# Attention sums stored unturned and scaled by spread reciprocals at the load, with the zero fills issued early

## The edit

The sums of a head are copied to SBUF and stored as they lie, in a buffer of their own for even and odd heads. SyncE then waits for the store and reads the head's denominators back, spread over 128 partitions by 16 columns; in the next head but one (after its first step's mask) VectorE takes their reciprocals, and SyncE stores these. A block loads the sums by dimension and the reciprocals spread over 16 partitions each, and VectorE multiplies the two (128 x 1024). The transposes of the heads and those of T1, with their copies, are gone. The zero fills move from the last head to heads 4 and 8.

```diff
 # SyncE, heads
-def store_att(it):
-    wait(sp, "att_sb", 2 * it + 2)
-    sp.dma_start(dst[...], att).then_inc(s_["att_out"], 16)
+def store_sums(m):
+    wait(sp, "o_sb", m + 1)
+    sp.dma_start(sums_dram[m], O_sb[:, m % 2]).then_inc(s_["o_out"], 16)
+def load_denominators(m):
+    wait(sp, "o_out", 16 * (m + 1))
+    if m >= 2:
+        wait(sp, "rd_sb", m - 1)
+    for c in range(QC):
+        src = sums_dram[m, STRIP * c + HD:STRIP * c + HD + 1, :].rearrange("o (p f) -> (o p) f", f=S // P)
+        sp.dma_start(den[c * STRIP:(c + 1) * STRIP, m % 2], src).then_inc(s_["den_in"], 16)
+def store_reciprocals(m):
+    wait(sp, "rd_sb", m + 1)
+    sp.dma_start(rden_dram[m].rearrange("(p f) -> p f", p=P), rden[:, m % 2]).then_inc(s_["rd_out"], 16)
 ...
     load_halves(sp, K_st, Q_st, halves_dram, n + 1, 1 - par, s_[f"stk{1 - par}"])
-if par == 0 and not first:
-    store_att(it - 1)
+if n in (4, 8):
+    first_block["fill"](sp, n // 4 - 1)
 ...
+if n >= 2:
+    store_reciprocals(n - 2)
+if n >= 1:
+    store_sums(n - 1)
+    load_denominators(n - 1)
 ...
-store_att(NPAIR - 1)
+store_sums(B * H - 1)
 # VectorE, heads
-def normalise(m, par):
-    wait(dve, "oT_ps", m + 1)
-    nc.vector.reciprocal(rden, oT[:, :, :, HD]).then_inc(s_["rden_sb"], 1)
-    nc.vector.tensor_tensor(dst, oT[:, :, :, 0:HD], rden..., ALU.mult).then_inc(s_["att_sb"], 1)
+def invert(m):
+    wait(dve, "den_in", 16 * QC * (m + 1))
+    if m >= 2:
+        wait(dve, "rd_out", 16 * (m - 1))
+    nc.vector.reciprocal(rden[:, m % 2], den[:, m % 2]).then_inc(s_["rd_sb"], 1)
 ...
-if s == 5 and not (first and par == 0):
-    normalise(n - 1, 1 - par)
+if s == 0 and n >= 2:
+    invert(n - 2)
 # TensorE, heads
-def transposes(m, par):
-    wait(pe, "o_sb", m + 1)
-    for j in range(CT):
-        i = nc.tensor.transpose(ps[:, ACC + par, j * P:(j + 1) * P], O_sb[:, j * P:(j + 1) * P], ident[:, :])
-    i.then_inc(s_["oT_ps"], 1)
 # last head, block 0: T1 at steps 7 to 10 gone, scale at step 9 on VectorE, Y at steps 10 and 11
 # blocks
+ORDER = [("DN", 0)] + ... ("RD", 0) behind ("CA", 0)
+# DN: SyncE waits for the last sums' store and loads the last denominators
+# RD: VectorE takes the last two heads' reciprocals, SyncE stores them
-uses = {"T1": (T1, T1 + 1), ...}
+uses = {"T1": (), ...}
+def load_sums(sp, m):
+    need(sp, r_ps, turn[(m - 1, Y + 1)] + 1 if m else 0)
+    if m == 4:
+        sp.wait_ge(*after["scaled"])
+    b, c = divmod(m, QC)
+    for k in range(KD):
+        heads = slice(b * H + k * (H // KD), b * H + (k + 1) * (H // KD))
+        sp.dma_start(aT[:, k], sums_dram[heads, STRIP * c:STRIP * c + HD, :]).then_inc(a_in, 16)
+        src = rden_dram[heads, c * CH:(c + 1) * CH].unsqueeze(1).to_broadcast([H // KD, HD, CH])
+        sp.dma_start(scale_in[:, k], src).then_inc(a_in, 16)
+def scale(dve, r):       # at T1's place in ORDER
+    dve.wait_ge(a_in, 64 * (r + 1))
+    nc.vector.tensor_tensor(aT, aT, scale_in, ALU.mult).then_inc(at_sb, 1)
 # ScalarE, first Silu behind the heads
-act.wait_ge(*att_stored)
+act.wait_ge(*after["read"])       # the last sums are stored
```

More of the change, by code:

```diff
@@ L78, in emit @@
         attn_dram = dram("attn_dram", [T, D])
+        sums_dram = dram("sums_dram", [B * H, P, CH])
+        rden_dram = dram("rden_dram", [B * H, S])
         halves_dram = nc.dram_tensor("halves_dram", [4, B * H, HD, 2, S], F32, kind="Internal").ap()
@@ L87, in emit @@
         late_keys = prologue(**common)
-        layer(**common, attend=attention, late_keys=late_keys)
+        layer(**common, attend=attention, by_rows=True, late_keys=late_keys, sums_dram=sums_dram, rden_dram=rden_dram)
         flags = small[:, FLAGS:FLAGS + B * H // 2 + 1].bitcast(I32)
@@ L97, in emit @@
             prologue_shifted(**common)
-            layer(**common, attend=attention_shifted)
+            layer(**common, attend=attention_shifted, by_rows=False, sums_dram=None, rden_dram=None)
 def carve(t, at, *shape):
@@ L450, in prologue, with attention @@
     return late_keys
-def attention(nc, sem, ident, xT, V_all, decay, small, w_qk, w_unit, K_st, Q_st, work, ps, attn_dram, halves_dram, first_block, late_keys, **_):
+def attention(nc, sem, ident, xT, V_all, decay, small, w_qk, w_unit, K_st, Q_st, work, ps, halves_dram, first_block, late_keys, sums_dram, rden_dram, **_):
     probs = carve(work, 0, 3, S)
     Vg = carve(work, 10240, 2, KT, STRIP)
-    O_sb = carve(work, 11264, CH)
-    att = carve(work, 11776, KT, 2 * HD)
+    O_sb = carve(work, 11264, 2, CH)
     split = carve(work, 12288, 2, CH)
@@ L461, in attention @@
     wide = wide_mask(small)
-    rden = carve(small, 256, CT, QC)
+    den = carve(small, 256, 2, S // P)
+    rden = carve(small, 288, 2, S // P)
     bound = carve(small, 928, 2)
@@ L469, in attention @@
     ACC = 6
-    names = ("vg w proj_ps proj_free prep_link prep_sb sc_ps masked exp_done pv_done o_sb oT_ps rden_sb att_sb far_read far_sq far_sb").split()
+    names = ("vg w proj_ps proj_free prep_link prep_sb sc_ps masked exp_done pv_done o_sb rd_sb far_read far_sq far_sb").split()
     s_ = {n: sem("a_" + n) for n in names}
-    s_.update(att_out=sem("a_att_out"), stk0=sem("a_stk0"), stk1=sem("a_stk1"), out0=sem("a_out0"), out1=sem("a_out1"))
+    s_.update(o_out=sem("a_o_out"), den_in=sem("a_den_in"), rd_out=sem("a_rd_out"), stk0=sem("a_stk0"), stk1=sem("a_stk1"), out0=sem("a_out0"), out1=sem("a_out1"))
     bd_all, bd_link, flag = sem("a_bd_all"), sem("a_bd_link"), sem("a_flag")
@@ L545, in _ @@
         def _(sp):
-            def store_att(it):
-                wait(sp, "att_sb", 2 * it + 2)
-                dst = attn_dram.rearrange("(b t p) (u d) -> b u p t d", b=B, p=P, d=2 * HD)
-                sp.dma_start(dst[bass.ds(it // (H // 2), 1), bass.ds(it % (H // 2), 1)].rearrange("b u p t d -> p (b u t) d"), att).then_inc(s_["att_out"], 16)
+            def store_sums(m):
[11 more added lines that the diff above has]
+                sp.dma_start(rden_dram[m].rearrange("(p f) -> p f", p=P), rden[:, m % 2]).then_inc(s_["rd_out"], 16)
             def pair(it, prep, first, last, third):
@@ L565, in pair @@
                         load_halves(sp, K_st, Q_st, halves_dram, n + 1, 1 - par, s_[f"stk{1 - par}"])
-                    if par == 0 and not first:
-                        store_att(it - 1)
+                    if n in (4, 8):
+                        first_block["fill"](sp, n // 4 - 1)
                     if end:
-                        wait(sp, "att_out", 16 * H // 2)
+                        wait(sp, "o_out", 16 * H)
+                        wait(sp, "rd_out", 16 * H)
                         wait(sp, "w", NPAIR - PPU)
@@ L573, in pair @@
                         first_block["sync"](sp)
+                    if n >= 2:
[3 more added lines that the diff above has]
+                        load_denominators(n - 1)
+                    if end:
                         wait(sp, "sc_ps", n * NHALF)
@@ L588, in _ @@
             first_block["gpsimd_start"](pool)
-            prime(pool, "vg", "w", "att_out", "stk0", "stk1", "out0", "out1", "far_sq", "far_sb")
+            prime(pool, "vg", "w", "o_out", "den_in", "rd_out", "stk0", "stk1", "out0", "out1", "far_sq", "far_sb")
             def values(m, par):
@@ L634, in _ @@
             first_block["vector_start"](dve)
-            prime(dve, *"proj_free prep_link prep_sb masked o_sb rden_sb att_sb far_read".split())
+            prime(dve, *"proj_free prep_link prep_sb masked o_sb rd_sb far_read".split())
             def mask(turn, n, s, kt):
@@ L672, in copy_sums @@
                 wait(dve, "pv_done", (m + 1) * NSTEP)
-                nc.vector.tensor_copy(O_sb, ps[:, ACC + par]).then_inc(s_["o_sb"], 1)
-            def normalise(m, par):
-                wait(dve, "oT_ps", m + 1)
-                oT = ps[:, ACC + par].rearrange("p (j c d) -> p j c d", j=CT, c=QC)
-                nc.vector.reciprocal(rden, oT[:, :, :, HD]).then_inc(s_["rden_sb"], 1)
[L679 to L684, removed]
+                if m >= 2:
+                    wait(dve, "o_out", 16 * (m - 1))
+                nc.vector.tensor_copy(O_sb[:, par], ps[:, ACC + par]).then_inc(s_["o_sb"], 1)
+            def invert(m):
+                wait(dve, "den_in", 16 * QC * (m + 1))
+                if m >= 2:
+                    wait(dve, "rd_out", 16 * (m - 1))
+                nc.vector.reciprocal(rden[:, m % 2], den[:, m % 2]).then_inc(s_["rd_sb"], 1)
             def set_flag():
@@ L710, in pair @@
                                 set_flag()
+                            if s == 9:
+                                first_block["scale"](dve, 0)
+                            if s == 12:
                                 first_block["constants"](dve)
-                            if s == 11:
                                 first_block["first_statistics"](dve, 0)
-                            if s == 12:
+                            if s == 13:
                                 first_block["first_norm"](dve, 0)
```

(106 more changed lines are left out.)

## What the kernel has to compute

```python
x = L0_attn_x                                    # (2, 2048, 256), 16 heads of 16
# attention of layernorm(x):
scores = einsum('bhqd,bhkd->bhqk', qh, k_rec) / sqrt(256) * exp(-0.01 * |q - k|)
out = einsum('bhqk,bhkd->bhqd', softmax(scores), v_rec)
x = x + layernorm(out.transpose(0, 2, 1, 3).reshape(b, s, d) @ W_o)
# mixture of experts on layernorm(x): 2 shared experts, and the best 2 of 16 routed ones
x = x + layernorm(ffn(layernorm(x)))
```

## The kernel as it stood

| what | value |
|---|---|
| median of three runs | 1386.06 us (1385.41 to 1390.76) |
| the profiled execution, its own time | 1379.74 us |
| its span in the trace | 1378.0 us |
| TensorE (PE) busy | 1261.4 us, 92% of the span |
| ScalarE (ACT) busy | 1051.9 us, 76% |
| VectorE (DVE) busy | 727.7 us, 53% |
| from 200 to 800 us: PE, ACT, DVE busy | 597.7, 544.1, 313.7 us |
| 16 stores of two heads' result to `attn_dram` | 256 KB each, 7.1 us from issue to landing |
| 2 zero fills, in the last head | 17.5 us from issue to landing |

### Profiler output for the unedited kernel

The page is one execution under the profiler, slowest core; times in us unless marked ns, Lnnn a source line. Parts: engine busy times, 40 slices in busy tenths (PEclk is TensorE's granted clock), DMA queues, the critical chain, the costliest instruction groups (busy, mean ns, idle before and its releaser), DMA issues. The chain is left out here.

```text
span 1378.0 us, 23838 instructions
## 1 busy us (share of the span) xinstructions
PE 1261.4 (92%) x8112; PEld 516.9 (38%) x8113; DVE 727.7 (53%) x1948; ACT 1051.9 (76%) x1419; POOL 635.4 (46%) x745
## 2 busy tenths in 40 slices
PE   7999999999999999999999999999978868789871
PEld 5722232322332222232322222232345546657540
DVE  5644545455454554545455444444235576676664
ACT  4579898898989989898898999999944434534532
POOL 3535454444544445454444555454104544324574
PEclk9999999999999999999999999999989988899996
DMA  7966676556766556676556764576942235558842
GB/s 210 307 163 155 161 151 161 119 136 159 156 161 128 153 131 157 162 150 160 122 133 160 157 127 100 120 145 131 256 100 99 85 112 168 165 176 244 254 124 92
DMA packets 141006, 211.89 MB, mean 154 GB/s; under 512 B 56848, under 2 KB 102544, under 8 KB 132624
## 3 DMA queue, kind: packets, MB, share of 16 engines
q1 hardware_dynamic: 133456, 192.27, 56.4%
q0 software_dynamic: 6144, 16.79, 3.8%
q10 hardware_dynamic: 1280, 1.25, 0.3%
HBM read 147.32 MB, written 67.11 MB: 156 GB/s over the span
## 5 line engine op out<-in xcount | busy, mean ns | idle before, releaser
L843 ACT ACTIVATE work<-ps 128x1024 f32<-128x1024 f32 (+1 forms) x1024 | 858.1, 932 | 80.8 <-DVE ps L641 37.3
L766 PE MATMUL ps<-work 128*32 128x512 f32 x4096 | 547.5, 607 | 1.1
L607 POOL TENSOR_TENSOR work<-work 128x512 f32<-128x512 f32 x248 | 258.3, 1042 | 380.1 <-DVE work L649 378.5
L754 PE MATMUL ps<-Q_st,K_st 64*128 64x512 f32 x2048 | 385.8, 451 | 10.0 <-POOLq L597 4.7
L754 PEld LDWEIGHTS ps<-Q_st,K_st 64*128 64x128 f32 x2048 | 166.0, 184 | 428.3 <-ACT work L843 373.0
L641 DVE TENSOR_TENSOR ps<-ps,small 128x256 f32<-128x256 f32 (+1 forms) x512 | 184.5, 360 | 252.7 <-PE ps L754 252.5
L649 DVE TENSOR_SCALAR work<-ps 128x512 f32<-128x512 f32 x248 | 171.1, 690 | 227.8 <-PE ps L754 227.8
L609 POOL TENSOR_SCALAR work<-work 128x512 f32<-128x512 f32 x248 | 163.8, 660 | 21.7
L766 PEld LDWEIGHTS ps<-work 128*32 128x32 f32 x4096 | 81.8, 108 | 172.9 <-issue 161.2
L2203 POOL DMA_INDIRECT xs_dram<-part,decay x64 | 67.0, 1046 | 58.6 <-DMA xs_dram<-part,decay 27.2
L2221 POOL DMA_INDIRECT xT<-y_dram,decay x64 | 65.8, 1028 | 58.7 <-DMA xT<-y_dram,decay 30.6
(11 more groups left out here) (187 smaller groups left out, 1128.3 us busy)
## 6 DMA issues: line engine op xcount, KB each, us to landing
K_st<-halves_dram SPq DMA_DIRECT2D x248, 256.0 KB, 6.0
Q_st<-halves_dram SPq DMA_DIRECT2D x248, 128.0 KB, 6.3
halves_dram<-work SPq DMA_DIRECT2D x56, 512.0 KB, 3.9
work<-xs_dram SPq DMA_DIRECT2D x96, 128.0 KB
y_dram<-work SPq DMA_DIRECT2D x48, 256.0 KB
work<-in_L_attn_x SPq DMA_DIRECT2D x16, 512.0 KB, 4.2
halves_dram<-K_st SPq DMA_DIRECT2D x8, 512.0 KB, 4.4
attn_dram<-work SPq DMA_DIRECT2D x16, 256.0 KB, 7.1
```

The lines of the kernel that those rows point to most:

```text
L607: nc.gpsimd.tensor_tensor(p, p, p, ALU.mult).then_inc(s_["far_sq"], 1)
L754: m = nc.tensor.matmul(ps[:, half_of(turn, s, k) + c % 2], K_st[tile, par, a, kt * P:(kt + 1) * P], Q_st[tile, par, a, half * CH:(half + 1 ...
L766: m = nc.tensor.matmul(ps[STRIP * c:STRIP * (c + 1), ACC + par], Vg[:, par, kt], probs[:, probs_of(turn, s), chunk(c)], start=s == 0, stop ...
L843: nc.scalar.activation(probs[:, probs_of(turn, s), chunks[0] * CH:(chunks[-1] + 1) * CH], src, ACT.Exp, scale=SCALE).then_inc(s_["exp_done ...
```

## Timing with the edit

Run time went down by 1.1%.

The changed kernel takes 1371.55 us (median of five, 1368.08 to 1374.58), against 1386.06 us before: a ratio of 0.9891, 95% interval 0.9864 to 0.9918. That is 14.5 us less, where 22 were forecast. The profiled execution, the fastest of the five, took 1368.08 us, with a span of 1364.5 us in the trace, 13.5 us under that of before; busy are PE 1238.6, ACT 1040.4 and DVE 722.8 us.

The account below looks back on a forecast made before the run. The prediction took TensorE to set the pace in the heads and summed 17 + 5 + 1 + 2 - 3 = 22 us, so 1386 - 22 = 1364 us, with 1349 to 1377 in 8 cases of 10.

Parts of the forecast that it names:

- The heads: In the heads: four transposes leaving TensorE save 0.58 us a head, 17 us over about 30 heads.
- The step from back-to-back work on TensorE to its pace: In the heads: TensorE, busy 597.7 of 600 us, sets the pace, so whatever leaves it shortens the head.
- The seam: Last head to block 1's Y: with both turns gone, Y was expected 5 us earlier.
- The last head: In the last head: two copies of 0.6 us leave ScalarE, which is close to full, for 1 us gained.
- The zero fills, moved early: Heads 4 and 8: sums' store queues behind a fill, delaying the denominators' read; 3 us charged for VectorE's waiting.
- The later blocks: Six later blocks: TensorE's T1 was mostly hidden, VectorE gets 1.2 us each; 2 us of gain counted in all.
- VectorE's 1.2 us a block: In the six later blocks: VectorE gets 1.2 us more work each, counted within the 2 us of gain.
- The way to a slower time: Odd heads: VectorE waits 5 us for denominators, adding 75 us, about 1439 us; held unlikely (slower by over 0.5%: 0.09).

## Looking back

### Why the prediction was right in direction and too large

The main cause of the measured 14.5 us is that four transposes per head left TensorE, which sets the pace of the heads: 17.6 us over thirty heads. About 6 us of the lead over the kernel before were given back in the blocks behind the heads, as much as was lost between blocks 6 and 7, where SyncE was held at one load with the experts' row fetches behind it. The times within a kernel are from the profiled executions.

- **The heads: 17 us forecast, from 0.58 us a head; 17.6 measured.** The step from back-to-back work on TensorE to its pace held. With the transposes alone put back, thirty heads took 867.65 us, as before (867.87) and not 850.26; with VectorE's division alone put back they took 850.35. The Trainium skill, in "Trainium Kernel Development and Optimization", section Performance Expectations, warns that matmul busy time is a bad metric for how close a kernel is to roofline. That is no objection here: the 99.6% busy (597.7 of 600 us) was read as no gap to the next instruction, not as peak, and the experiment bore that out.
- **The seam, from the last head to block 1's Y (its multiplication by W_o): 5 us earlier forecast; 3.0 measured.** Y started 4.28 us behind the last head's copy of its sums, in place of 7.27. The transposes, the division and the turning of block 1's rows did go, but the end of the heads' program, the multiplication by the reciprocals and the wait for the logits' reading stayed between.
- **The last head: 1 us forecast, 0.3 measured** (40.24 to 39.98). The forecast went by the copies that leave a nearly full ScalarE. In the changed kernel it is block 0's norm that holds the end of this head: ScalarE waited 2.34 us for GpSimd's part of it, and TensorE 5.78 us for ScalarE, where its longest wait there had been 2.10.
- **The zero fills, moved early: a charge of 3 us for VectorE's waits; none measured.** The queueing that was feared came: the store of sums behind the first fill took 12.7 us to land, against 7.7 in the median. But VectorE sat idle ahead of none of its 30 reciprocals in the heads, and thirty heads took 850.26 us with the fills in heads 4 and 8 and 850.10 without them. What the prediction did not see is that the changed kernel needs them early: with the fills back in the last head it took 1379.63 us, 8 us more, while the kernel before did not care (ratio 0.9998 with the fills alone moved). Of the 8 us the trace shows 6.2 by block 1's statistics. The last head was 2.8 us longer, with block 0's Y waiting for constants whose last load was issued 10.4 us later; from its end to block 1's statistics it took 3.7 us more, with the last denominators read 12.1 us later, behind a store that took 12.4 us to land in place of 2.8. The two waits were not tried apart.
- **The later blocks: 2 us of gain forecast; 6.0 lost in the profiled execution, from block 1's statistics (the start of its first norm) to the end.** This is the step that failed. It weighed TensorE's turning of the rows against VectorE's multiplication by the reciprocals and left out what frees the tile that the next load fills. Before, a load waited for the turning, a block's first step; now the sums are loaded straight into the operand of Y, and the load waits until Y has ended. SyncE works in order, and behind block 7's load stand the row fetches of the experts. It stood until 1125.59 us, the fetched rows came late, TensorE waited 9.60 us for them, and the lead fell from 17.0 to 11.0 us between the statistics of blocks 6 and 7. With only that load moved behind Y in SyncE's order, the wait was gone, the lead at block 7 was 16.1 us and the kernel took 1366.15 us. The totals of those two kernels overlap in their intervals, so that the whole kernel gains 5 us by it is likely and not shown. What shows the cause is the stretch between the statistics of blocks 6 and 7: 29.6 us in both kernels with the old loads, 35.6 to 37.2 in all four in which SyncE stood at the load for some 12 us, and 29.19 in both with the load later. The Trainium skill, in "Perfetto Trace Analysis", section DMA Instruction — HWDGE (DVE, Sync), puts the semaphore wait of a DMA instruction in the issuing sequencer, ahead of the reported start, and frees the sequencer for the next instruction only after it. The trace agrees: the wait of 12 us does not appear as a long instruction but as nothing issued from 1113.61 to 1125.59.
- **VectorE's 1.2 us a block, counted against the gain of the later blocks: nearly hidden.** Behind block 1's Y TensorE waited for the multiplication once, 0.8 us ahead of block 3's Y. With the multiplication doubled and the load moved, that wait was 2.4 us, and the kernel took 1363.47 us, no more than with the load moved alone.
- **The way to a slower time, a read of denominators as long as a store (7.6 us) in every odd head, did not come.** The read took 1.5 us, and no head was longer for it.

The sum of the profiled spans closes: 17.6 + 0.3 + 2.9 (from the last copy to block 1's statistics) - 6.0 - 1.3 (a later first head, ahead of anything changed) = 13.5 us. Of the 6.0 in the blocks, 2.5 were lost between the statistics of blocks 1 and 6 and 6.0 between 6 and 7, and 2.5 came back behind block 7.

What stays open are these two 2.5 us. They are not clear of the scatter: between blocks 1 and 6 the two kernels with the old loads took 113.3 and 115.5 us, the six with the new ones 115.8 to 119.1, and behind block 7 all eight took 197.5 to 202.8. A part of the first is seen in the shared experts' down product of block 2, which lasted 3.38 us at a mean granted clock of 0.54 where it had lasted 1.99 us at full clock before; that the missing transposes made the clock fall there was not tried.

### What to carry to other kernels

When a copy or a transpose between a load and its use is removed, ask what now frees the loaded tile, and which transfers stand behind that load in the issuing engine's program; the gap shows as nothing issued, not as a long instruction. In these heads, where TensorE worked back to back with no gaps, work taken off it was worth its length in the timeline (0.58 us a head forecast, 0.59 measured), and work taken off VectorE nothing that could be measured. And a move that is worth nothing alone (here the fills) may still be needed by the rest of a change. Where totals of single executions scatter by as much as the loss that is looked for, compare a short stretch that holds the suspected wait over all kernels at hand: here 29.2 to 29.6 us without the wait and 35.6 to 37.2 with it.

### What the runs showed of the hardware

- A read of 2 KB, spread over 32 partitions, lands 1.5 us after its issue in the heads (600 to 659 us), while a store of 256 KB issued behind a head's loads takes 7.1 us, and one behind a zero fill 12.7: the store, not the small read back, is the long part of this round trip through memory.
- In the last head of the changed kernel TensorE stood still for 5.78 us, and its granted clock fell from 1.00 to 0.50 (1.2 GHz, the lower of the two levels) before it worked again. It was back at 1.00 from 1001 us, when the product for the router's logits began, which lasted 1.96 us. With the fills back in the last head TensorE stood still there just as long, but the clock was still 0.50 from 1002 to 1012 us, and the same product lasted 3.60 us. What decided when it came back was not tried.
- Equal code behind the heads took 350.8 to 356.7 us in four kernels: the total of a single profile places a loss there to within some 5 us, and the experiments that settled it are those whose wait disappeared in the trace.
